# Moving the end of a group's row maxima by two steps in a fused attention and expert kernel

## The diff under test

The last of a group's maxima come in step 5 of the preceding group and no longer in step 3: steps 0 to 5 make items 8 to 31 of the next group, steps 6 and 7 items 0 to 7 of the one after it. `FIRST`, the number of items made ahead of the loop, is 40 and no longer 48. `split_max` goes to step 5, turning the maxima to the end of step 6. Four pieces of work between the steps of the last batch come later: turning the attention output (2, 5) to (3, 2), projecting it (2, 7) to (3, 4), turning the norm (3, 4) to (3, 6), the router's first layer (3, 6) to (3, 7).

```diff
-        TURN_OUT, TURN_MAX = LAG, 5
+        TURN_OUT, TURN_MAX = LAG, 6
+        NEXT = 6
         EXTRAS = (0, TURN_OUT, TURN_MAX, ST - 1)
-        FIRST = ITEMS * 3 // 2
+        FIRST = 2 * ITEMS - 4 * NEXT
 
         def slot(st, i):
-            return MAXB + (4 * st + i + sum(e < st for e in EXTRAS)) % 3
+            return MAXB + (FIRST + 4 * st + i + sum(e < st for e in EXTRAS)) % 3
 
-        TURN_ATTENTION, PROJECT_OUT, TURN_NORM, HIDE = (2, 5), (2, 7), (3, 4), (3, 6)
+        TURN_ATTENTION, PROJECT_OUT, TURN_NORM, HIDE = (3, 2), (3, 4), (3, 6), (3, 7)
...
-            for i in range(ITEMS // 2):
+            for i in range(FIRST - ITEMS):
                 reduce(ITEMS + i, 1, i, MAXB + (ITEMS + i) % 3)
...
-                        ahead = 1 if st < ST // 2 else 2
+                        ahead = 1 if st < NEXT else 2
...
-                        if st == 3 and not (last and g == NG - 1):
+                        if st == NEXT - 1 and not (last and g == NG - 1):
                             split_max(NG * b + g + 2, g + 1)
...
                 if c == 0:
                     pe.wait_ge(scores_read, ITEMS * NG * B)
-                    pe.wait_ge(out_ready, NG * B - 2)
+                    pe.wait_ge(max_copied, NG * B)
+                    pe.wait_ge(out_ready, NG * B - 1)
...
-            for i in range(ITEMS // 2):
+            for i in range(FIRST - ITEMS):
                 if i == 3:
                     turn_max(1, KEYED)
...
-                        ahead = 1 if st < ST // 2 else 2
+                        ahead = 1 if st < NEXT else 2
                         maxima = not (last and g + ahead >= NG)
-                        if maxima and st == ST // 2:
+                        if maxima and st == NEXT:
                             pe.wait_ge(stack_loaded[(g + 2) % NG], 16 * LOADS * (b + 1 + (g + 2) // NG))
```

## The computation

```python
def xattn(q, k, v, Wq, bq, Wo, bo):            # q 4x512x256, k and v 4x1024x256
    qp, kp, vp = (heads(t @ Wq.T + bq) for t in (q, k, v))
    attn = softmax(0.25 * einsum('blhe,bshe->bhls', qp, kp))
    return merge(einsum('bhls,bshd->bhld', attn, vp)) @ Wo.T + bo
def ffn(x):                                    # 2048 tokens, 20 experts of 256x256
    logits = gelu(x @ wg1 + bg1) @ wg2 + bg2
    gates = the two largest of softmax(logits[:, :20]), else 0
    return sum(gates[:, e] * (x @ We[e] + be[e]) for e in range(20))
x = x + xattn(layernorm(x), ctx, ctx, ...)
x = x + ffn(layernorm(x))
```

## The kernel as it stood

| what | value |
|---|---|
| time, median of 3 runs (lowest, highest) | 754.11 us (748.96, 758.07) |
| the profiled execution's own time | 752.04 us |
| its span | 750.3 us |
| mean granted TensorE clock | 0.947 of full |
| TensorE busy | 697.7 us (93%) |
| VectorE busy | 592.2 us (79%) |
| ScalarE busy | 333.3 us (44%) |
| the 512 reductions of L921 | 322.0 us, 685 ns each |
| chain that ended last | TensorE 67%, VectorE 14% |

### Profiler output for the unedited kernel

How to read it: one execution, slowest core, us unless ns; L and a number is a source line. 1 busy time by engine, 2 the same in 40 slices (tenths; PEclk the granted TensorE clock), 3 DMA queues, 4 the chain that set the end, 5 groups by cost and what they waited for, 6 DMA issues and landing times.

```text
span 750.3 us, 11716 instructions
## 1 busy us (share of the span) xinstructions
PE 697.7 (93%) x3649; PEld 408.0 (54%) x3649; DVE 592.2 (79%) x1263; ACT 333.3 (44%) x399; POOL 45.8 (6%) x38
## 2 busy tenths in 40 slices
PE   6877697999999999899999999989999999999997
PEld 5666343333333333333333333458888888888886
DVE  4888695999999999699999977457777777858665
ACT  4554004776777776477677758731400200110000
POOL 2000000000000000000000031114500100000000
PEclk9999556999999999799999979989999999999999
DMA  5997995234554235523445002205200000000000
GB/s 171 334 372 230 298 173 143 50 56 70 86 86 68 58 53 84 86 40 55 78 85 86 9 2 93 64 1 189 70 0 29 0 0 29 1 0 19 10 0 28
DMA packets 51786, 62.04 MB, mean 83 GB/s; under 512 B 14434, under 2 KB 37406, under 8 KB 51742
## 3 DMA queue, kind: packets, MB, share of 16 engines
q1 hardware_dynamic: 45406, 55.21, 32.2%
q10 hardware_dynamic: 6336, 6.29, 2.5%
HBM read 39.86 MB, written 21.23 MB: 81 GB/s over the span
## 4 chain that ended last, share of the span: by engine, by line
PE 67%; DVE 14%; issue 3%; ACT 2%; DMA 1%; SPq 0%; DVEq 0%
PE psum L1277 30%; PE psum L1152 15%; DVE max_part L921 13%; PE psum L1184 13%; PE psum L1176 3%; ACT probs L834 2%; PE psum L1214 2%; DMA q_stack<-max_rows 1%; PE psum L1166 1%; PE psum L1235 1%; PE psum L1243 1%; DVE total L1064 0%; PE psum L1158 0%; PE psum L1227 0%; PE psum L1199 0%
## 5 line engine op out<-in xcount | busy, mean ns | idle before, releaser
L921 DVE TENSOR_REDUCE max_part<-psum 128x1 f32<-128x512 f32 x512 | 322.0, 685 | 41.3 <-PE psum L1152 35.4
L834 ACT ACTIVATE probs<-psum 128x1024 f32<-128x1024 f32 x256 | 247.9, 1022 | 104.9 <-PE psum L1176 103.8
L1152 PE MATMUL psum<-w_t,q_stack 48*128 48x512 f32 x512 | 216.2, 507 | 12.8 <-DVE max_part L921 6.5
L1277 PE MATMUL psum<-w_t,x_t 128*128 (+1 forms) x960 | 226.9, 396 | 0.0
L1277 PEld LDWEIGHTS psum<-w_t,x_t 128*128 128x128 f32 x960 | 182.0, 191 | 38.6 <-DVE total L1064 0.4
L1152 PEld LDWEIGHTS psum<-w_t,q_stack 48*128 48x128 f32 x512 | 91.0, 200 | 185.0 <-DVE max_part L921 173.2
L1064 DVE SCALAR_TENSOR_TENSOR total<-psum,gates,total 128x256 f32<-128x256 f32 x320 | 137.5, 478 | 62.8 <-PE psum L1277 58.2
L1176 PE MATMUL psum<-q_stack,w_t 50*128 50x512 f32 x512 | 137.2, 444 | 7.4 <-DMA q_stack<-max_rows 5.5
L1184 PE MATMUL psum<-probs,w_t 128*17 128x512 f32 x1024 | 139.0, 615 | 0.8 <-ACT probs L834 0.8
L1176 PEld LDWEIGHTS psum<-q_stack,w_t 50*128 50x128 f32 x512 | 67.4, 193 | 23.9 <-ACT probs L834 8.9
L453 PE MATMUL psum<-tok_t,wq_t 128*128 128x512 f32 x144 | 35.8, 401 | 3.0 <-DVE stage L284 2.3
(11 more groups left out here) (101 smaller groups left out, 337.0 us busy)
## 6 DMA issues: line engine op xcount, KB each, us to landing
w_t<-k_parts SPq DMA_DIRECT2D x96, 128.0 KB, 4.6
k_parts<-stage SPq DMA_DIRECT2D x16, 512.0 KB, 7.8
q_stack<-q_parts SPq DMA_DIRECT2D x96, 64.0 KB, 3.8
w_raw<-in_L_ffn_We_dram SPq DMA_DIRECT2D x20, 256.0 KB, 5.1
v_parts<-v_stage SPq DMA_DIRECT2D x8, 544.0 KB, 9.1
w_t<-v_parts SPq DMA_DIRECT2D x16, 272.0 KB, 5.7
c_in<-in_ctx_dram ACTq DMA_DIRECT2D x8, 512.0 KB, 6.9
q_parts<-stage SPq DMA_DIRECT2D x8, 512.0 KB, 9.2
```

Of the source, the lines that this page charges most:

```text
L834: nc.scalar.activation(probs[:, st % PB, 2 * i:2 * i + 2, :], psum[:, KEYED + 2 * i:KEYED + 2 * i + 2, :], ACT.Exp, scale=SCALE).then_inc( ...
L921: nc.vector.tensor_reduce(max_part[:, group % 2, j, t, half:half + 1], psum[:, bank, :], AX_X, ALU.max).then_inc(scores_read, 1)
L1152: nc.tensor.matmul(psum[:, bank, :], q_stack[held, g, h, t * P:(t + 1) * P], k_stack[held, g, h, half * 512:(half + 1) * 512], start=True, ...
L1277: last = nc.tensor.matmul(psum[:, EXPERT + t, :], x2_t[c % 2][:, a, k, t * P:(t + 1) * P], w_t[:, bass.ds(p, 1), w, k, :], start=(m == 0), ...
```

## Measured

The kernel now needs 5.0% more time.

The change made the kernel slower: 792.75 us, the median of 4 runs (785.82 to 803.15), against 752.69 us for the kernel before (4 runs, 748.96 to 758.07). The ratio is 1.0496, 95% interval 1.0377 to 1.0615. Ratios here compare the means of the runs and leave out a run more than 1.5% above the fastest of its kernel (here 803.15), so they differ a little from the quotient of the medians. The profiled execution took 789.46 us, its span is 787.7 us, 37.4 us longer than before.

What follows compares the result with a forecast made beforehand. The prediction took the attention loop to be bound by a tight ring of TensorE and VectorE, neither with room to make up lost time. It summed 754.1 + 31 + 1.5 = 786.6, rounded to 785 us, range 769 to 797.

Steps and rivals of the forecast that it cites:

- The loop has no room, so a wait on TensorE lengthens it by its whole length: Attention loop: TensorE and VectorE form a tight ring, steps 2.68 us apart, and neither can make up lost time.
- The stores land too late by 1.7 to 2.5 us, 2.1 in the sum: Group starts: maxima land near 421.9 against a need at 419.47, so TensorE waits some 1.7 to 2.5 us.
- 15 waits of 2.1 us = 31 us: Attention loop: fifteen group boundaries, each with a TensorE wait of 2.1 us that nothing gives back, add 31 us.
- Eight fewer maxima ahead of the loop save next to nothing: Loop start: held by the first group's stores, 11.00 us to land, so fewer maxima only add TensorE idle time.
- Up to 1.5 us for two more steps with maxima in the last batch, nothing for the norm and router work: Last batch: two steps regain maxima, 2.68 us instead of at least 1.95, up to +1.5 us; squeezed norm and router work nothing.
- The strongest case for the other side, stores in time and 5.5 us saved, 749 us: Loop and start-up: stores land in time and 8 x 0.69 = 5.5 us of maxima are saved, about 749 us; no separate chance.

## Afterwards

### Why the time came out as it did, and why the prediction was nearly right

The main cause is the place of the hand-over. Each group's maxima reach the score stack by a turn on TensorE, a copy on ScalarE and four DMAs issued in a row by SyncE, which takes 4.53 us from the turn to the matmul that reads them. The change starts this one step (2.7 us) later, and the next group's first matmul waits for it: 15 waits of 1.67 us on average on TensorE, 25.0 us in all, and longer stretches at half the TensorE clock. With that wait alone taken away from the changed kernel, its stores still issued at the same moments but to rows that no matmul reads, the time was 755.85 us against 792.75 with it and 754.91 for the kernel before.

The prediction was 785 us in a range of 769 to 797, and 792.75 us were measured. The mechanism was foreseen; that the number came so close is partly luck, as waits that were taken too long made up for a clock loss that was left out. Point by point:

- **The loop has no room, so a wait on TensorE lengthens it by its whole length.** Right within 0.1 us. In the first two groups at full clock, waits of 1.55 and 1.38 us made the group 1.44 and 1.26 us longer than before.
- **The stores land too late by 1.7 to 2.5 us, 2.1 in the sum.** Too large: the wait was 1.67 us on average. The landing was taken as at least 2.1 us from issue, from a row over all transfers into the stack. That row tells nothing of these stores of 4 KB, which the profile gives no time to landing; it holds the loads of 64 KB alone. The chain of waits after the change has 1.78 us for the last store. The other error went the same way: the prediction's times leave TensorE 2.33 us of work behind the turn (416.79 less 414.46 in the kernel before); it had 3.1 us, as the old step's last score tile (0.50 us) comes first and that step became 0.27 us longer.
- **15 waits of 2.1 us = 31 us.** This is the step that failed, though its figure came out near the measured growth (+32.2 us over the 14 group periods between the second and the last copy of the maxima). The waits in these periods sum to 22.5 us and passed on about 21; some 11 us more lie in longer periods, most of them with half-clock stretches, which the prediction did not have at all. It priced a wait by its own length, while long waits also cost clock. Between these two copies TensorE was at half clock for 55 us, against 20 in the kernel before, 17 with the wait taken away, and 20 when TensorE waited for only two of the four stores, 0.3 us in place of 1.7 (759.51 us): the clock loss came and went with the long waits.
- **Eight fewer maxima ahead of the loop save next to nothing.** They saved 2 to 3 us at the loop's start, as far as single profiled executions tell. The changed kernel's loop began at 113.96 us against 117.1 before: 0.9 us of that was there at the first copy, and the rest is 8.78 us in place of 11.00 from the issue of the first group's fourth store to its landing. A kernel with 44 maxima ahead began at 113.94 us; three with 48 began at 116.0 to 117.1. That the first group's stores hold the start is right, but they landed sooner, and why stays open.
- **Up to 1.5 us for two more steps with maxima in the last batch, nothing for the norm and router work.** The nothing was wrong. With that work moved late and nothing else the kernel took 4.6 us longer than before (ratio 1.0076, interval 1.0037 to 1.0114), with TensorE waiting 3.2 us for the norm that is now needed two steps after the projection. The 1.5 us were not measured alone.
- **The strongest case for the other side, stores in time and 5.5 us saved, 749 us.** The stores were not in time. With maxima one step later, the late work in the last batch and the turn left at step 5, all but one were (0.55 us of wait), and the kernel took 757.20 us, 1.0028 of before (0.9990 to 1.0066). That is 2.3 us less than with the late work alone, with overlapping intervals: what the earlier start may save, the late work takes.

The turn is the harmful half and not the maxima: with the turn moved to step 6 while the maxima ended in step 3 as before, and the last batch's work late, the kernel took 803.38 us, 43.9 us more than with the late work alone. That this is more than the whole change costs goes with longer waits (28.6 us in the loop) and more half-clock time (72 us between the second and the last copy); why both were so high is open. With maxima in step 5 and no wait for the stores, nothing was lost (755.85 us).

### What to carry to other kernels

For a value that goes through several engines and a DMA back into an operand, measure the whole way from its last producer to its first reader in the trace (here 4.53 us) and compare it with the work that lies in between; a shift by one step matters only if it crosses that. Take the landing time from the chain of waits for that very transfer, and look whether a row of landing times holds that transfer at all. In a loop where TensorE feeds everything, count a wait of a microsecond or more at more than its length, as half-clock time may follow it. An item moved out of the start saves little while something else holds the start (here 2 to 3 us of the 5.5 that eight items take).

### What the runs showed of the hardware

The half-clock stretches in the loop come behind pauses. In the changed kernel one of 20 us begins about 1.6 us after the 1.67 us wait that ended at 262.90 us, and a shorter one of about 3 us follows the wait that ended at 294.35 us. The lower clock shows in all the runs that the ratios use and not in the profiled ones alone: their mean granted clock is 0.910 to 0.929 in the two kernels with long waits and 0.936 to 0.954 in the five others. The kernel before has two such stretches in the loop, from about 305 and about 435 us, with no wait for stores; each follows a hold-up on VectorE. The chain of waits of the kernel before at both places (start us, us, what):

```profile
300.49 0.07 DVEq L1099
300.57 2.76 issue
...
304.08 1.29 DVE max_part L921 x2
```

```profile
432.44 2.02 DVE max_split L933
```

L1099 is the back edge of VectorE's own loop (the jump back to its start), where it issued nothing for 2.76 us while a finished score tile lay ready; L933 is a cast of 16 elements per partition that takes 0.17 us elsewhere. The rows of clock around the first:

```profile
290.00:300.00 10.00, 9.82 (x60) 3.53 (x61) 9.54 (x18) 7.45 (x9) 0.00 (x0) 1.00 0.16 35
300.00:305.00 5.00, 3.19 (x19) 1.07 (x19) 2.42 (x5) 2.56 (x4) 0.00 (x0) 1.00 0.12 34
305.00:310.00 5.00, 4.59 (x17) 1.68 (x18) 3.43 (x6) 2.03 (x2) 0.00 (x0) 0.56 0.99 160
310.00:315.00 5.00, 5.00 (x22) 1.93 (x22) 2.73 (x6) 1.94 (x2) 0.00 (x0) 0.50 0.81 129
```

TensorE was busy for 3.19 of 5 us, and then had half its clock for 10 us; that period took 28.80 us where its neighbours took 22.76. Not every pause did this: of the 14 waits after the change between the 2nd and the last copy seven, of 1.37 to 2.02 us, had a drop before or within 2 us of their end, of about 3 to 20 us, and seven, of 1.38 to 1.69 us, had none. So what a single wait costs in clock can't be told from its length alone. The Trainium skill, page "TensorE: Matmul & The Clock Gate", section "HAM oscillation — how this bites in real kernels", describes matmuls that are thrown back to the lower clock by DMA waits of about 3 to 5 us between them. This trace shows the same sequence of wait and lower clock behind shorter waits, of about 1.7 us, in some groups and not in all.
